# Pooling on VectorE, a new order ahead of the experts, a later first silu, and the last expert norm in PSUM

## The edit

The pooled means no longer come from TensorE products with a column of ones. VectorE reduces the transposed tokens, three times from their copy in SBUF and once, for the last block, from PSUM. The order of TensorE becomes: first `u` half, gate 1, `up` of pair 0, second `u` half, bias, `up` of pair 1, both `z` halves, gate 2, `down` of pair 0; the gelu of pair 0 runs before the second `u` half is read. Group 0's `z` is copied without silu, and its two silus run on ScalarE after the gelus of pair 2. The norm of the last sequence keeps its data in PSUM bank 5, with one operation more, and the first y product on TensorE waits for the end of that norm instead of the last expert addition.

```diff
-    order = events("w0 w1 T00 T01 v0 T02 T03 pool0 gate0 T10 u00 w2 u01 gate1 up0 z00 w3 z01 gate2 bias")
-    readers = events("A00 S00 A01 S01 B00 A02 S02 w0 w1 B01 C00 V10 A03 S03 B02 p0 C01 T00 B03 p1 C02 T01 v0 C03 first0 T02 T03 pool0 gate0 T10 "
-                     "choose0 V11 C11 w2 p2 sum0 negate u00 u01 gate1 C12 z00 w3 p3 C13 z01 gate2 bias up0")
+    order = events("w0 w1 T00 T01 v0 T02 T03 gate0 T10 u00 w2 gate1 up0 w3 u01 bias up1 z00 z01 gate2")
+    readers = events("A00 S00 A01 S01 B00 A02 S02 w0 w1 B01 C00 V10 A03 S03 B02 p0 C01 T00 B03 p1 C02 T01 v0 pool0 C03 first0 pool1 T02 pool2 T03 pool3 gate0 T10 "
+                     "choose0 V11 C11 u00 w2 p2 sum0 gate1 negate hidden0 C12 w3 p3 C13 u01 bias z00 z01 gate2")
...
-        if p + 1 < PAIRS0:
+        if 1 < p + 1 < PAIRS0:
             order.append(("up", p + 1))
         order += events(tensor.get(p, "")) + [("down", p)]
-        readers.append(("hidden", p))
+        if p:
+            readers.append(("hidden", p))
+        if p == 2:
+            readers += events("silu0")
...
# ScalarE
+                        if use == 0 and k == PAIRS - 1:
+                            act.wait_ge(sem["pooled_ready"], PAIRS)
                         act.activation(xnT[:, toks], ps[:, k], ACT.Copy).then_inc(sem["ln_copied"], 1)
...
+                elif kind == "z" and g == 0:
+                    act.activation(z_s[:, 0, 1], side, ACT.Copy).then_inc(sem["side_free"], 1)
                 elif kind == "z":
                     act.activation(z_s[:, g % 2, 1], side, ACT.Silu).then_inc(sem["side_free"], 1)
...
+            def first_silu():
+                act.wait_ge(sem["side_free"], SIDE["z", 0, HALVES - 1] + 1)
+                act.activation(z_s[:, 0], z_s[:, 0], ACT.Silu).then_inc(sem["z_ready"], 1)
+                act.activation(u_s[:, 0], u_s[:, 0], ACT.Silu).then_inc(sem["u_ready"], 1)
...
# VectorE
             def bias():
-                dve.wait_ge(sem["side_free"], SIDE["gate", 2] + 1)
...
+                if p == 0:
+                    dve.wait_ge(sem["side_free"], SIDE["gate", 2] + 1)
                 dve.wait_ge(sem["e0_down"], p + 1)
                 after(dve, "e0_added", p)
+                if p == PAIRS0 - 1:
+                    m = ps[:, 5, 0:2 * D].rearrange("p (t d) -> p t d", d=D)
...
+            def last_level0(second):
+                b, r = SEQS - 1, (SEQS - 1) % 2
+                m, q = (ps[:, 5, n * SEQ:(n + 1) * SEQ].rearrange("p (t d) -> p t d", d=D) for n in range(2))
+                c = yg[:, r, SEQ:2 * SEQ].rearrange("p (t d) -> p t d", d=D)
+                st = seqstat[:, r]
...
+                if not second:
+                    dve.wait_ge(sem["e0_added"], PAIRS0)
+                    link(1, dve.tensor_reduce(st[:, 0], m, AX.X, ALU.add))
+                    link(2, dve.tensor_scalar(st[:, 1], st[:, 0], 1.0 / D, None, ALU.mult))
+                    link(3, dve.tensor_tensor(c, m, over(st[:, 1]), ALU.subtract))
+                    link(4, dve.tensor_tensor(m, m, over(st[:, 1]), ALU.subtract))
+                    link(5, dve.tensor_tensor(q, m, c, ALU.mult))
+                    link(6, dve.tensor_reduce(st[:, 0], q, AX.X, ALU.add))
+                    dve.tensor_scalar(st[:, 2], st[:, 0], 1.0 / D, LN_EPS, ALU.mult, ALU.add).then_inc(sem["ln0_var"], 1)
+                    return
+                dve.wait_ge(sem["ln0_pow"], b + 1)
+                link(7, dve.tensor_tensor(m, m, over(st[:, 3]), ALU.mult))
+                link(8, dve.tensor_tensor(m, m, gb[:, 0].unsqueeze(1).broadcast_to([P, 2, D]), ALU.mult))
+                link(9, dve.tensor_tensor(m, m, gb[:, 1].unsqueeze(1).broadcast_to([P, 2, D]), ALU.add))
+                dve.tensor_tensor(acc[:, 2 * b:2 * b + 2], acc[:, 2 * b:2 * b + 2], m, ALU.add).then_inc(sem["ln0_added"], 1)
...
                 elif ev[0] == "pool":
-                    dve.wait_ge(sem["side_ready"], SIDE[ev] + 1)
-                    dve.tensor_copy(pooled[:], side[:, 0:SEQS]).then_inc(sem["side_free"], 1)
+                    k = ev[1]
+                    last = k == PAIRS - 1
+                    dve.wait_ge(sem["ln_turned" if last else "ln_copied"], STAGE["T"]["T", 0, k] + 1)
+                    dve.tensor_reduce(pooled[:, 2 * k:2 * k + 2], seqs(ps[:, k] if last else xnT[:, k * COLS:(k + 1) * COLS]), AX.X, ALU.add).then_inc(sem["pooled_ready"], 1)
...
# TensorE
-                if use == 0:
-                    if k == 0:
-                        pe.wait_ge(sem["halfconst"], 3)
-                    for b in (2 * k, 2 * k + 1):
-                        for two in range(2):
-                            last = pe.matmul(side[:, b:b + 1], xn[:, 2 * b + two], ones1[:], start=(two == 0), stop=(two == 1))
-                    if k == 3:
-                        last.then_inc(sem["side_ready"], 1)
...
                     if N == 0:
-                        pe.wait_ge(sem["e0_added"], PAIRS0)
+                        pe.wait_ge(sem["ln0_added"], SEQS)
...
-                    pe.wait_ge(sem["side_free"], SIDE["pool", 0] + 1)
+                    pe.wait_ge(sem["pooled_ready"], PAIRS)
...
             def bias():
-                pe.wait_ge(sem["side_free"], SIDE["gate", 2] + 1)
+                pe.wait_ge(sem["side_free"], SIDE["gate", 1] + 1)
```

More of the change, by code:

```diff
@@ L186 @@
          for kind in "ASBCTV"}
-SIDE = {ev: n for n, ev in enumerate(ev for ev in ORDER if ev[0] in ("pool", "gate", "u", "z", "x", "dt", "b", "t", "y", "xt", "logits", "finish"))}
+SIDE = {ev: n for n, ev in enumerate(ev for ev in ORDER if ev[0] in ("gate", "u", "z", "x", "dt", "b", "t", "y", "xt", "logits", "finish"))}
 MAIN, MAIN_READERS = (evs[:evs.index(("end",))] for evs in (ORDER, READERS))
@@ L336, in build @@
         w_tap = sb("w_tap", [P, 2, TAPS, INNER])
-        ones1 = sb("ones1", [P, 1])
         w_out = sb("w_out", [P, 2, HALVES, D])
@@ L544, in _ @@
             pool.memset(ones8[:], 1.0).then_inc(sem["halfconst"], 1)
-            pool.memset(ones1[:], 1.0).then_inc(sem["halfconst"], 1)
-            pool.wait_ge(sem["halfconst"], 3)
             pool.memset(row[:], 0.0).then_inc(sem["row_zeroed"], 1)
@@ L731, in side_part @@
                     act.activation(u_s[:, g % 2], u_s[:, g % 2], ACT.Silu).then_inc(sem["u_ready"], 1)
-                    if g:
-                        act.preload_act_table_set("natural_log_exp_and_others")
+                    act.preload_act_table_set("natural_log_exp_and_others")
                 elif kind == "b":
@@ L886, in _ @@
                     choose()
+                elif ev[0] == "silu":
+                    first_silu()
                 elif ev[0] == "hidden":
@@ L1219, in pair, with over, link @@
                     .then_inc(sem["e0_added"], 1)
+            def last_level0(second):
[3 more added lines that the diff above has]
+                st = seqstat[:, r]
+                def over(t):
+                    return t.unsqueeze(2).broadcast_to([P, 2, D])
+                def link(k, ins):
+                    ins.then_inc(sem["ln0_step"], 1)
+                    dve.wait_ge(sem["ln0_step"], 8 * b + k)
+                if not second:
[13 more added lines that the diff above has]
+                dve.tensor_tensor(acc[:, 2 * b:2 * b + 2], acc[:, 2 * b:2 * b + 2], m, ALU.add).then_inc(sem["ln0_added"], 1)
             def level0(b, second):
+                if b == SEQS - 1:
+                    last_level0(second)
+                    return
                 p, r = 2 * b + 1, b % 2
@@ L1698, in gate @@
                 else:
-                    pe.wait_ge(sem["halfconst"], 3)
+                    pe.wait_ge(sem["halfconst"], 2)
                     last = pe.matmul(side[:, 0:2 * SEQS], ones8[:], wdiag[:].rearrange("p b k -> p (b k)"),
```

## The computation

```python
xn = layernorm(x)                                   # first level
x = x + L0_attn(xn) + L0_ffn(xn)                    # the change is in this half
xn = layernorm(x)
x = x + L1_attn(xn) + L1_ffn(xn)

def L0_attn(x):     # x + forward + backward mamba, on a second layer norm of x
    xz = norm(x) @ Win.T;  u, z = split(xz)
    u = silu(conv4(u) + convb);  B, C, dt = from(u @ Wx.T)
    h[t] = exp(dt*A) * h[t-1] + dt*u*B;  y = h.C + u*D     # 16 states, scan over 256 tokens
    return (y * silu(z)) @ Wout.T

def L0_ffn(x):      # mixture of experts, routed per sequence, top 2 of 8
    rw = softmax(x.mean(axis=1) @ Wr + br)          # the pooled means of each sequence
    tk_w, tk_i = top_k(rw, 2);  tk_w = softmax(tk_w)
    out = sum_k tk_w[k] * (gelu(x @ W1[tk_i[k]] + b1) @ W2[tk_i[k]] + b2)
    y = out + x
    return (y - mean(y)) / sqrt(var(y) + eps) * gamma + beta
```

## Baseline

| | |
|---|---|
| median of 3 runs | 854.9 us |
| the profiled execution | 857.5 us, span 855.7 us |
| busy, share of the span | TensorE 81%, VectorE 69%, ScalarE 69%, GpSimd 49% |
| GpSimd's `drive` products (L584, 160) and `hc` products (L592, 128) | 203.8 and 163.4 us busy |

### Profiler output for the unedited kernel

The page is one execution under the profiler, slowest core; times in us unless marked ns, Lnnn a source line. Parts: engine busy times, 40 slices in busy tenths (PEclk is TensorE's granted clock), DMA queues, the critical chain, the costliest instruction groups (busy, mean ns, idle before and its releaser), DMA issues.

```text
span 855.7 us, 13132 instructions
## 1 busy us (share of the span) xinstructions
PE 696.7 (81%) x4243; PEld 483.0 (56%) x4243; DVE 586.6 (69%) x851; ACT 592.3 (69%) x1220; POOL 416.2 (49%) x362
## 2 busy tenths in 40 slices
PE   6899976887877978879769766588897898889886
PEld 4588845565665655746647546577682333334433
DVE  6335689997988979879778778984425445554542
ACT  3255468888988788878797886955526666765663
POOL 6110167897987978969768877940000000000000
PEclk8889988799897998978869978989998999999998
DMA  3224545565563544636535439500300000000000
GB/s 108 99 54 140 167 131 151 142 183 144 151 189 125 169 146 142 191 105 174 154 117 154 149 102 273 189 1 1 98 1 1 1 1 1 1 1 1 13 13 26
DMA packets 48131, 85.80 MB, mean 100 GB/s; under 512 B 6320, under 2 KB 11448, under 8 KB 48064
## 3 DMA queue, kind: packets, MB, share of 16 engines
q1 hardware_dynamic: 48064, 84.96, 33.0%
HBM read 83.37 MB, written 1.57 MB: 99 GB/s over the span
## 4 chain that ended last, share of the span: by engine, by line
PE 44%; ACT 24%; issue 15%; DVE 14%; POOL 2%; DVEq 0%; DMA 0%; POOLq 0%; ACTq 0%
ACT scaled L794 5%; ACT ps L778 5%; PE ps L1659 5%; PE ps L1710 3%; PE ps L1951 3%; PE ps L1725 3%; PE ps L1597 3%; ACT decay_sb L778 3%; DVE moe L1091 2%; PE ps L1920 2%; PE ps L1639 2%; DVE ps L1091 2%; PE ps L1928 2%; DVE hc L1099 2%; PE ps L1601 2%
## 5 line engine op out<-in xcount | busy, mean ns | idle before, releaser
L584 POOL TENSOR_TENSOR drive<-dtu,b_sb 128x512 f32<-128x512 f32 x160 | 203.8, 1281 | 1.1 <-DMA b_sb<-bc_rows 0.4
L592 POOL TENSOR_TENSOR hc<-moe,c_sb 128x512 f32<-128x512 f32 x128 | 163.4, 1277 | 47.3 <-DVE moe L1091 47.1
L1091 DVE TENSOR_TENSOR_SCAN moe<-ps,drive 128x512 f32<-128x512 f32 x128 | 153.4, 1199 | 0.0
L1659 PEld LDWEIGHTS ps<-ident,hc 128*128 128x128 f32 x1024 | 133.0, 156 | 32.5 <-issue 26.3
L1659 PE MATMUL ps<-ident,hc 128*128 128x128 f32 x1024 | 150.2, 299 | 0.0
L998 ACT ACTIVATE probs<-ps 128x1024 f32<-128x1024 f32 (+1 forms) x96 | 87.9, 916 | 79.0 <-PE ps L1928 68.0
L1091 DVE TENSOR_TENSOR_SCAN ps<-decay_sb,ps 128x512 f32<-128x512 f32 x96 | 117.4, 1223 | 35.4 <-PE ps L1639 20.4
L1639 PE MATMUL ps<-ident,scaled 128*128 128x128 f32 x384 | 67.0, 302 | 71.0 <-ACT scaled L794 63.5
L794 ACT ACTIVATE scaled<-dtuT,bT 128x128 f32<-128x128 f32 x384 | 121.4, 388 | 0.0
L778 ACT ACTIVATE ps<-dt,negA 128x510 f32<-128x510 f32 x160 | 105.9, 676 | 2.7 <-DVE ps L1103 1.7
L597 POOL TENSOR_TENSOR stat<-stat,halfc 128x4 f32<-128x4 f32 x7 | 7.0, 1006 | 204.2 <-DVE stat L1319 204.2
(11 more groups left out here) (264 smaller groups left out, 1210.4 us busy)
## 6 DMA issues: line engine op xcount, KB each, us to landing
b_sb<-bc_rows SPq DMA_DIRECT2D x128, 256.0 KB, 3.3
c_sb<-bc_rows SPq DMA_DIRECT2D x128, 256.0 KB, 3.4
wbuf<-in_pack SPq DMA_DIRECT2D x16, 514.0 KB, 3.3
wbuf<-in_pack SPq DMA_DIRECT2D x8, 512.0 KB, 4.1
x_sb<-in_x SPq DMA_DIRECT2D x4, 256.0 KB, 3.5
out<-x_sb SPq DMA_DIRECT2D x4, 256.0 KB, 2.3
w_in<-in_w_in SPq DMA_DIRECT2D x1, 512.0 KB
bc_rows<-bcx SPq DMA_DIRECT2D x8, 64.0 KB, 2.9
```

Source lines behind the costliest of these rows:

```text
L584: pool.tensor_tensor(drive_of(N, half), dtu[:, N // STATES % 2, half], b_sb[:, N % B_RING], ALU.mult) \
L592: pool.tensor_tensor(hc[:, 2 * (N % DEEP) + half], h_of(q), c_sb[:, N % C_RING], ALU.mult).then_inc(sem["hc_pooled"], 1)
L1091: dve.tensor_tensor_scan(h_of(q)[:, turn], decay_bank(q)[:, turn], source[:, turn], 0.0, ALU.mult, ALU.add).then_inc(sem["scan_done"], 1)
L1659: last = pe.matmul(ps[:, Y_BANK + half, block], hc[:, 2 * (N % DEEP) + half, block], ident[:], start=False, stop=True, is_transpose=True, ...
```

## Timing with the edit

The edit saved 1.4% of the run time.

The changed kernel took 846.73 us (median of 4 executions, 844.67 to 848.67), the kernel before 855.61 us (4 executions, 852.6 to 859.49): ratio 0.9863, 95% interval 0.9828 to 0.9898. The ratio and its interval are those on record and not the quotient of the two medians, which is 0.9896: by the medians the change saves 8.9 us, by the ratio 11.7 (8.7 to 14.7). The forecast was 845 us in a range of 839 to 851.

A forecast was written before the change was run, and what follows sets the result against it. TensorE was taken to bound the kernel from 13 to 106 us, and GpSimd's product groups nearly all of the scan's forward half. 854.9 - 7 (head) - 3 (last norm) gave 845 us, range 839 to 851.

The forecast's parts named there:

- 7 us in the head: Ahead of the first down product: 2.2 + 1.4 + 1.5 + about 2, counted as 7 us saved.
- two waits of about 0.7 us that remain: In the head: two waits for the side bank, about 0.7 us each, named as counting against the gains.
- the gate and first projection 2.2 us earlier: Head: column products leave TensorE, the last layer norm block sets the pace; start about 2.2 us earlier, not 5.
- the wait of 1.4 us before the second half's projection goes: Head, TensorE: first up products and their gelu fill the 1.41 us wait before that projection; 1.4 us counted.
- 1.5 us because silu's table load no longer stands before the gate's last product: Head: load gone from between second z product and gate's last product, which had waited 1.64 us; 1.5 us counted.
- about 2 us because the bias and second up products run at full clock: Head, TensorE: up and bias products run at full instead of half clock; about 2 us saved.
- the later silu costs nothing: Experts: group 0's silu, some 3.4 us with load, plus a gelu load; ScalarE half idle, TensorE has 7 us queued.
- 3 us from the last norm: Scan start: VectorE's 128x256 operations near 0.42 us instead of 1.45, one operation more; 3 us saved, passed on to GpSimd.
- the way to the other side: Half clock through first projection and first experts, silu holding up the fourth pair, new wait before first y product: 856 us.

## Afterwards

### Why the prediction was right, and which of its terms were not

The measured outcome, 846.73 us against 855.61 (ratio 0.9863), has one main cause: TensorE reaches the first down product 5.2 us earlier, most of it by the new order of its products ahead of the experts. With only that order and the later silu it came 4.9 us earlier in one profile and 3.7 in another. From the first `u` product to the first down product the kernel needs 20.1 to 21.3 us in five profiles with the new order and 25.4 in three with the old one, and the expert stage, which TensorE bounds, ends that much sooner. The second cause is the last expert norm in PSUM: alone it put everything behind the first states of the scan 3.0 us earlier, and the time fell by 3.3 us (ratio 0.9961, interval 0.9930 to 0.9993). Together they are the 8.1 us that the changed kernel leads by at the first softmax block. The pooling on VectorE alone brought the scan forward by 1.3 us. In the whole time the parts can't be ranked: the pooling alone took 2.9 us off (0.7 to 5.1), and the order alone 2.2, which its interval (0.9945 to 1.0002) doesn't tell from nothing. The order's gain is shown in the head, not in the time of that kernel.

- **Forecast: 7 us in the head. Measured: 5.2.** The first scan moved from 114.97 to 109.81 us with the whole change; with the order alone by 4.8 us in one profile and 2.0 in another, with the pooling alone by 1.3. The sum of the forecast (2.2 + 1.4 + 1.5 + 2) names two waits of about 0.7 us that remain, and does not take them off; with them off it is 5.7. It also leaves out a wait of 0.78 us ahead of the gate's second product, which went too. From the copies of the taps (31.14 us before, 31.10 after) to the first down product TensorE's four waits of 1.41, 0.78, 1.64 and 0.27 us became two of 0.69, which is 2.7 us, and the faster bias and up products gave 2.4.
- **Forecast: the gate and first projection 2.2 us earlier.** The gate came 1.1 us earlier in the profile of the change and 1.8 with the pooling alone. In the changed kernel TensorE's small products for the row of the `dt` bias ran at half clock until 18.7 us; behind them ScalarE copied their result, scaled the first block and only then, at 20.69 us, copied the third transposed block, for which VectorE's reduction waited 1.67 us (0.81 with the pooling alone). I had the layer norm's last block as what sets the pace; by these rows it was this copy. The lead of 1.07 us at the first `u` product was used up by the end of that projection (31.10 against 31.14 us for what follows), most of which ran at half clock. That is this profile's and not the change's: with the silus at their old place, the head otherwise the same, the projection started at 24.97 and what follows at 29.93.
- **Forecast: the wait of 1.4 us before the second half's projection goes.** Right: it was 1.41 us in all three profiles with the old order and is not there with the new one.
- **Forecast: 1.5 us because silu's table load no longer stands before the gate's last product.** Wrong in size and in cause. The wait did fall, from 1.64 to 0.69 us, and one of 0.27 us behind it went; but a wait of 0.69 us ahead of the second z product came, so that 0.5 us is left of it. And with the silus put back at their old place in the changed kernel it was 0.75 us, since the load ran beside the second z product, while ScalarE had nothing else to do. Before, ScalarE was still copying taps until 42.57 us, and the load could begin only then, when the z product was nearly done (42.9). By these rows, what shortened the wait is that the taps' product moved ahead, and not that the silu moved.
- **Forecast: about 2 us because the bias and second up products run at full clock.** Right, and a little more: 2.05 and 1.99 us against 2.66 and 3.78, together 2.4. In all three profiles with the old order the up products took 3.78 us, in all five with the new one 1.99. The old order has TensorE idle for 1.64 us and then 0.27 just before them, the new one does not. The Trainium skill, "TensorE: Matmul & The Clock Gate", section "What's actually happening", says that the throttled state is the default and that activity releases it; these rows agree, with 3.78 us after the waits and 1.99 without them.
- **Forecast: the later silu costs nothing. Measured: 0.87 us.** I counted 7 us of queued work on TensorE. But from the end of the third pair's gelus (52.62 us) to where the fourth down product would have started (58.09, 3.95 us after the third) it had only 5.5 us, and ScalarE needed 5.8 for two loads, two silus, a copy and the first gelu. The fourth down product started 0.44 us late and ran 0.43 us longer, at the pace of the gelus. With the silus at their old place this wait was gone and the time no worse (845.17 us). So the later silu brought nothing that can be measured.
- **Forecast: 3 us from the last norm. Measured: 3.0.** With this norm alone in PSUM, GpSimd's product of 134.53 us stood at 131.68, although the scan had started 0.16 us later, and the lead was still 2.97 us at the softmax block. (The forecast reads GpSimd's 367 us of products as nearly all of the forward half. They are spread over both directions, from 112 to 568 us, some four fifths of it; the wait is passed on all the same.) Four of the 128x256 operations had taken 1.4 us each and take 0.42, and GpSimd's two waits from 3.26 and 3.52 us to 2.34 and 1.78. VectorE's two parts of the norm shrank from 5.0 to 3.9 us (117.81 to 122.82, then 112.65 to 116.57) and from 3.7 to 1.7 us (128.47 to 132.13, then 122.22 to 123.94). The small operation on the statistics, still in SBUF beside a busy GpSimd, still took 1.10 us.
- **Forecast: the way to the other side, half clock through the head, a silu that holds up the fourth pair, and the new wait before the first y product, 856 us.** The first came in part (1 us lost in the first projection, in that profile), the second with 0.87 us, the third cost nothing that shows: the first y product waited 2.13 us for the norm's end, but started at 124.08 us where it had been at 130.14, more than the 5.16 us of the scan's lead.

That the time came out within 2 us of the forecast is in part luck. The two gains that the trace shows are 5.2 and 3.0 us, 8.2 together where the forecast has 10. The median fell by 8.9 us, by the ratio by 11.7, and the profiled execution was 12.8 us shorter. Three ratios of the parts alone multiply to 0.990, the whole measured 0.986; the intervals of the parts are each some 0.3% to either side, so this difference is not a finding.

What lies between 8.2 and 12.8 us is behind the first softmax block. The lead was 5.16 us at the scan's start with the whole change, 8.14 at the first softmax block and 12.8 at the end of the profiled execution. The last 4.7 us come from code that the change does not touch, and they go with TensorE's granted clock. From the first softmax block to the last ScalarE operation the eight profiles have the same 1238 TensorE instructions. Three need 207.0 us (TensorE busy 178.5, granted clock 0.93), among them the kernel before; three need 204.8 to 205.1 (175.5, 0.95); two need 202.2 and 202.3 (172.5, 0.97), among them the changed kernel. The kernel with the order alone had 204.8 in one profile and 206.9 in the other, so this differs between executions of one kernel. Whether the change makes the higher clock more frequent is not shown.

Within the scan, the order alone had a lead of 4.8 us at the start in its first profile and of 2.6 at the softmax block. Its scan groups took 55.15, 55.10 and 56.28 us there, and 54.6 each in its second profile, with the scan 2.81 us later. Which part of such shifts follows from where a change puts the scan, and which is chance, no run here settles.

### What to carry to other kernels

Where one engine bounds a stage, look at what stands in front of the stage: a wait that is filled with work that must be done anyway pays twice if the matmuls behind it then run at full clock. When a forecast lists waits that go, list those that come, and take them off the sum. Before moving a table load out of a chain, see in the timeline whether ScalarE is idle ahead of it; idle, the load hides, and putting it elsewhere can cost more. Short VectorE work that must run beside a busy GpSimd is a candidate for PSUM operands. And one profile's lead in a stretch is a sample: profile one kernel twice before a lead of a microsecond is believed, and compare the granted clock of stretches that the change does not touch.

### What the runs showed of the hardware

- The same kernel, profiled twice, had its gate at 23.50 and 24.97 us and its first scan at 110.16 and 112.97. TensorE's matmuls there are at half or full clock at different places. The Trainium skill, "TensorE: Matmul & The Clock Gate", section "What's actually happening", calls the number of slow matmuls at the start variable from run to run; this pair agrees. The clock column of the changed kernel's windows shows 1.00 for the head, while its transposes at 13.43 us took 1.12 us, where the kernel before took 0.66: the durations are to be believed.
- VectorE beside GpSimd: with its big operands in SBUF a 128x256 operation took 1.45 us, with its big input in PSUM 0.42, even where it wrote to SBUF. While GpSimd waited (131.01 to 134.53 us, kernel before), two with their operands in SBUF took 0.43 and 0.42 us. One on 128x2 with a single SBUF tensor took 1.10 us beside GpSimd, and 0.17 while it waited. The Trainium skill, "GPSIMD Engine Reference", section "Specifications", has the SBUF interfaces shared with VectorE for instructions with two SBUF inputs or in a 2-port mode; the first two durations agree.
- A table load on ScalarE took 1.28 us and began 0.01 us after the activation before it, without waiting for the product that the next activation reads; that activation began 0.02 us after the load.
- The same 1238 TensorE instructions behind the first softmax block kept TensorE busy for 178.5, 175.5 or 172.5 us, at a granted clock of 0.93, 0.95 or 0.97, and the stretch took 207.0, 204.8 to 205.1 or 202.2 to 202.3 us.
- The scan's second and third groups took 54.6 us each in four profiles and between 54.3 and 55.9 in the other four, with the same instructions; one kernel had 54.6 in one profile and 55.1 in another.
